# A new order of the gate stage, a split weight rounding, and the hidden rounding as 16-bit floats with an offset on ScalarE

## The diff under test

It reorders the gate stage, splits the rounding of a weight tile into three pieces, moves two weight loads ahead of the second barrier, and moves the rounding of `hq` from VectorE to ScalarE.

In the gate stage the chains of a group's first two tiles (`tile_chain(i0)`, `tile_chain(i0 + 1)`) run beside its output product. The chains of the other two (`late`, `late + 1`) run in the next iteration: one ahead of its q evictions, one behind the second of them. Their transposes stand behind the q products 3 and 6. The load of x for group j + 1 stands ahead of the stores of group j - 1. `xqb` has two buffers instead of one, `amx` four instead of two.

`hq` was rounded by adding and subtracting 12582912 into bf16; now ScalarE adds 1536 and writes FP16, and the second product starts from an offset term: -1536 times the column sums of the second weights (`corr`). The sums come from 64 matmuls with a matrix of ones at pipeline steps 4 to 19; four matmuls per token chunk put the term into PSUM.

```diff
 # sync (DMA queue), gate stage
-            for j in range(1, NC2 + 1):
-                if j < NC2:
-                    xt_load(j)
-                for i in range(4 * (j - 1), 4 * j):
-                    x2_store(i)
...
+            for j in range(NC2 + 1):
+                if j + 1 < NC2:
+                    xt_load(j + 1)
+                if j == NC2:
+                    e.wait_ge(s_qmm, 64)
+                    for n in range(4):
+                        cols = slice(n * 1024, (n + 1) * 1024)
+                        e.dma_start(out=w1q[:, :, cols],
+                                    in_=w1q_d[:, cols].rearrange("(c p) h -> p c h", p=128)).then_inc(s_w1l[n], 16)
+                    e.wait_ge(s_gmm, 64)
+                    for n in range(4):
...
+                if j >= 1:
+                    for i in range(4 * (j - 1), 4 * j):
+                        x2_store(i)
...
 # TensorE, gate stage
                             mm.then_inc(s_mm, 1)
+                            if j >= 2 and k == 0 and fo in (3, 6):
+                                quantised_transpose(4 * (j - 2) + (2 if fo == 3 else 3))
...
-                        if tl >= 2:
-                            quantised_transpose(i - 2)
+                    quantised_transpose(4 * (j - 1))
                 if j < NC2:
...
                 if j >= 1:
-                    quantised_transpose(4 * j - 2)
-                    quantised_transpose(4 * j - 1)
+                    quantised_transpose(4 * (j - 1) + 1)
...
 # ScalarE and VectorE, gate stage (VectorE shown)
             for j in range(NC2 + 1):
+                late = 4 * (j - 2) + 2
+                if j >= 2:
+                    tile_chain(late)
                 if j < NC2:
                     for fo in range(8):
...
+                        if j >= 1:
+                            gav_low(8 * (j - 1) + fo)
...
+                        if j >= 2 and fo == 1:
+                            tile_chain(late + 1)
...
                     o_evict(i0)
-                    for tl in range(3):
-                        o_evict(i0 + tl + 1)
-                        tile_chain(i0 + tl)
+                    o_evict(i0 + 1)
+                    tile_chain(i0)
+                    o_evict(i0 + 2)
+                    tile_chain(i0 + 1)
+                    o_evict(i0 + 3)
...
-                if j >= 1:
-                    tile_chain(4 * j - 1)
-                if j < NC2:
-                    for pr in range(8):
-                        n = 8 * j + pr
-                        v.wait_ge(s_gah, n + 1)
-                        if j >= 1:
-                            v.wait_ge(s_omm, 8 * j)
-                        v.scalar_tensor_tensor(out=gav_l[:, pr, :], in0=gav_h[:, pr, :], scalar=-1.0,
-                                               in1=gT[:, pr, :], op0=OP.mult, op1=OP.add).then_inc(s_gal, 1)
...
 # ScalarE: the evictions of the transposes
+                        if j >= 2 and fo in (3, 6):
+                            quantised_evict(late + (0 if fo == 3 else 1))
...
 # VectorE, first stage: the three pieces of a weight tile's rounding, and where they stand
-            def ternary_item(n):
-                k = 0 if n < 8 else 1
+            def ternary_above(n):
...
+            def ternary_below(n):
...
+            def ternary_join(n):
+                own.wait()
...
+                if 0 <= i - TERN0 - 1 < 16:
+                    ternary_join(i - TERN0 - 1)
...
+                        ternary_above(i - TERN0)
                     v.wait_ge(s_kexp, i + 1)
...
+                        ternary_below(i - TERN0)
...
-                if 0 <= i - TERN0 < 16:
-                    ternary_item(i - TERN0)
...
 # TensorE, third stage
+                    for tl in range(2):
+                        for half in range(2):
+                            t.matmul(out=po2[tl][:, half * 512:(half + 1) * 512], lhsT=off33[:, :],
+                                     rhs=corr[:, half * 512:(half + 1) * 512], start=True, stop=False)
...
+                if 4 <= p < 20:
...
+                    for s in (2 * (p - 4), 2 * (p - 4) + 1):
+                        for half in range(2):
+                            mm = t.matmul(out=po2[0][0:33, half * 512:(half + 1) * 512], lhsT=ones33[:, :],
+                                          rhs=w2q[:, s, half * 512:(half + 1) * 512],
+                                          start=(s == 0), stop=(s == 31))
...
 # VectorE, third stage
+                if p == 20:
+                    v.wait_ge(s_csum, 1)
+                    own.done(v.tensor_copy(out=corr[0:1, :], in_=po2[0][0:1, :]))
+                    own.done(v.tensor_copy(out=corr[32:33, :], in_=po2[0][32:33, :]))
+                    own.wait()
+                    v.scalar_tensor_tensor(out=corr[32:33, :], in0=corr[32:33, :], scalar=-1.0,
+                                           in1=po2[0][32:33, :], op0=OP.mult, op1=OP.add).then_inc(s_corr, 1)
-                q = p - (LP - 2)
-                if 0 <= q < NP:
-                    v.wait_ge(s_ml, q + 1)
-                    if q >= 4:
-                        v.wait_ge(s_w2, 2 * (q - 3))
-                    v.tensor_scalar(out=hq[:, q % 4, :, :], in0=Y[:, q % RP, :, :].rearrange("p t b -> p b t"),
-                                    scalar1=MAGIC, scalar2=-MAGIC, op0=OP.add, op1=OP.add).then_inc(s_rd, 1)
...
 # ScalarE, third stage, behind centre_tap(2 * p + 1)
+                q = p - (LP - 2)
+                if 0 <= q < NP:
+                    a.wait_ge(s_ml, q + 1)
+                    if q >= 4:
+                        a.wait_ge(s_w2, 2 * (q - 3))
+                    a.activation(out=hq[:, q % 4, :, :], in_=Y[:, q % RP, :, :].rearrange("p t b -> p b t"),
+                                 func=AF.Identity, bias=c1536[:, 0:1], scale=1.0).then_inc(s_rd, 1)
```

More of the change, by code:

```diff
@@ L97, in build_nc @@
         ceps = sbg("ceps", [128, 1])
-        cmagic = sbg("cmagic", [128, 2])
+        cmagic = sbg("cmagic", [128, 1])
+        c1536 = sbg("c1536", [128, 1])
         zpad = sbg("zpad", [128, 8])
@@ L180, in build_nc @@
         st3 = sb2("st3", [128, 2, 8])
-        xqb = sb2("xqb", [128, D], BF16)
+        xqb = sb2("xqb", [128, 2, D], BF16)
         xqs = sb2("xqs", [128, 2, 8, 128], BF16)
-        amx = sb2("amx", [128, 2, 4])
+        amx = sb2("amx", [128, 4, 4])
         pr5 = [ps2(f"pr{n}", [128, 512]) for n in range(5)]
@@ L203, in build_nc @@
         Y = sb3("Y", [128, RP, 256, 2])
-        hq = sb3("hq", [128, 4, 2, 256], BF16)
+        hq = sb3("hq", [128, 4, 2, 256], FP16)
+        corr = sb3("corr", [33, D], FP16)
+        ones33 = sb3("ones33", [128, 33], FP16)
+        off33 = sb3("off33", [33, 128], FP16)
         mx = sb3("mx", [128, 4, 256, 2])
@@ L256, in build_nc @@
         s_xqs = [sem("s_xqs0"), sem("s_xqs1")]
-        s_ivs = [sem("s_ivs0"), sem("s_ivs1")]
+        s_ivs = [sem(f"s_ivs{n}") for n in range(4)]
         s_w1l = [sem(f"s_w1l{n}") for n in range(4)]
@@ L267, in build_nc @@
             sem(n) for n in ("s_cm", "s_ct", "s_am", "s_rec", "s_fc", "s_dg", "s_bc", "s_sc", "s_ml", "s_rd"))
+        s_c33, s_csum, s_corr = sem("s_c33"), sem("s_csum"), sem("s_corr")
         s_po0, s_w2, s_fev, s_fsq, s_g, s_fst, s_fap, s_ow = (
@@ L400, in sync_program @@
                 w_load(n)
-            for j in range(1, NC2 + 1):
-                if j < NC2:
-                    xt_load(j)
-                for i in range(4 * (j - 1), 4 * j):
-                    x2_store(i)
[L406 to L409, removed]
+            for j in range(NC2 + 1):
[9 more added lines that the diff above has]
+                    for n in range(4):
+                        e.dma_start(out=w2q[:, 8 * n:8 * (n + 1), :],
+                                    in_=w2q_d[n * 1024:(n + 1) * 1024, :].rearrange("(s p) d -> p s d", p=128)
+                                    ).then_inc(s_w2l[n], 16)
+                if j >= 1:
+                    for i in range(4 * (j - 1), 4 * j):
+                        x2_store(i)
+                        if i + 2 < NT:
+                            xr_load(i + 2)
+                        if i >= 1:
+                            quantised_store(i - 1)
             quantised_store(NT - 1)
@@ L415, in sync_program @@
                 e.wait_ge(s_xqs[b], 256)
-                e.wait_ge(s_ivs[b], 256)
             for b in range(4):
+                e.wait_ge(s_ivs[b], 128)
                 e.wait_ge(s_w2ld[b], 96)
@@ L432, in sync_program @@
             chunk_load(0)
[L433 to L436, removed]
             chunk_load(1)
[L438 to L441, removed]
             residual_load(0)
@@ L481, in gpsimd_program @@
                     g.dma_start(out=xntl_d[i + 1], in_=xtl[:, b, :]).then_inc(s_xst[b], 16)
-                n = i - TERN0
+                n = i - TERN0 - 1
                 if 0 <= n < 16:
@@ L638, in tensor_program @@
                             mm.then_inc(s_mm, 1)
+                            if j >= 2 and k == 0 and fo in (3, 6):
```

(77 more changed lines are left out.)

8 lines of the change are left out of this document (4 added, 4 removed).

## The computation

```python
def bit_linear(x, w):                     # act_quant: 8 bits per token, weight_quant: -1, 0, 1
    return einsum('bsd,hd->bsh', act_quant(x), weight_quant(w))

def attn(x):                              # linear attention, 16 heads of 64
    q, k, v = split(x @ Wq + bq), split(x @ Wk + bk), split(x @ Wv + bv)
    q, k = elu(q) + 1, elu(k) + 1
    a = einsum('bhsd,bhde->bhse', q, einsum('bhsd,bhse->bhde', k, v))
    return (sigmoid(x @ Wg + bg) * merge(a)) @ Wo + bo

def ffn(x):
    h = bit_linear(x, w1)                 # 1024 -> 4096
    h = silu(depthwise_conv1d(h, taps=3, bias=True))
    return bit_linear(h, w2)              # 4096 -> 1024

x = x + layernorm(attn(layernorm(x)))
x = x + layernorm(ffn(layernorm(x)))
```

## The kernel as it stood

| what | before |
|---|---|
| median of 3 runs | 3660.6 us (3657.49 to 3813.01) |
| profiled execution, its own time | 3650.8 us |
| its span on the slowest core | 3649.2 us |
| TensorE busy (matmuls) | 2857.5 us, 78% |
| VectorE busy | 2001.8 us, 55% |
| ScalarE busy | 1290.5 us, 35% |
| GpSimd busy | 555.7 us, 15% |
| 100 to 500 us: TensorE busy, granted clock | 385.42 of 400 us, 0.98 |
| 1290 to 1700 us: the same | 279.86 of 410 us, 0.84 |
| 2700 to 3100 us: the same | 355.06 of 400 us, 0.99 |
| 2700 to 3100 us: VectorE, ScalarE busy | 357.08, 205.46 of 400 us |

### Profiler output for the unedited kernel

How to read it: one execution, slowest core, us unless ns; L and a number is a source line. 1 busy time by engine, 2 the same in 40 slices (tenths; PEclk the granted TensorE clock), 3 DMA queues, 4 the chain that set the end, 5 groups by cost and what they waited for, 6 DMA issues and landing times.

```text
span 3649.2 us, 47507 instructions; the slowest of 8 cores (3624.9 to 3649.2 us)
## 1 busy us (share of the span) xinstructions
PE 2857.5 (78%) x15660; PEld 1491.7 (41%) x15660; DVE 2001.8 (55%) x3523; ACT 1290.5 (35%) x1833; POOL 555.7 (15%) x618
## 2 busy tenths in 40 slices
PE   3999998896995775939395866852788889888887
PEld 1455444443442332414142332321455555555553
DVE  3445677653424233231414132243889889888885
ACT  3652222231323222221313132232445545545453
POOL 0111111110000000000000000000124434433445
PEclk9999999998997897969697887976999999999999
DMA  8662334303202112040502122126010110100101
GB/s 214 227 217 80 135 122 155 116 35 115 88 5 46 32 35 47 21 61 4 78 1 59 23 44 38 35 49 130 31 39 32 47 46 32 62 31 32 62 24 47
DMA packets 139459, 245.99 MB, mean 67 GB/s; under 512 B 62032, under 2 KB 88656, under 8 KB 137168
## 3 DMA queue, kind: packets, MB, share of 16 engines
q1 hardware_dynamic: 131664, 217.77, 22.6%
q0 software_dynamic: 7552, 25.18, 1.8%
HBM read 175.79 MB, written 67.13 MB: 67 GB/s over the span
## 4 chain that ended last, share of the span: by engine, by line
PE 41%; DVE 21%; issue 14%; DMA 10%; ACT 8%; SPq 2%; POOL 2%; DVEq 1%; ACTq 0%; POOLq 0%
PE pr L635 18%; PE ph L681 5%; DMA inv<-amx 5%; PE po L652 5%; PE pk L554 4%; PE pv L554 4%; DMA xl_b<-xntl 3%; DVE ph L1188 3%; DVE hb L1183 3%; DVE Y L1197 2%; PE po2a L695 2%; DVE hq L1243 2%; PE po2b L695 2%; POOL st L289 1%; ACT ph L883 1%
## 5 line engine op out<-in xcount | busy, mean ns | idle before, releaser
L681 PE MATMUL ph<-xqT,w1q_s 128*128 128x258 bf16 x4096 | 553.8, 278 | 124.3 <-DVE Y L1197 93.5
L681 PEld LDWEIGHTS ph<-xqT,w1q_s 128*128 128x128 fp8e4 x4096 | 394.5, 99 | 319.4 <-issue 198.1
L883 ACT ACTIVATE ph<-hb,cbcol,w1col 128x256 f32<-128x256 f32 x512 | 289.9, 566 | 546.9 <-DVE hb L1183 546.0
L289 POOL TENSOR_TENSOR st<-st,cst 128x1 f32<-128x1 f32 x96 | 80.7, 841 | 1875.3 <-DVE st L283 1863.4
L695 PE MATMUL po2a<-w2q_s,hq 128*128 128x512 fp8e4 x1024 | 307.9, 382 | 15.8 <-ACT ff L894 13.0
L520 POOL TENSOR_TENSOR Y<-Y,sc2B 128x512 f32<-128x512 f32 x256 | 306.4, 1227 | 78.7 <-ACT sc2B L929 78.5
L695 PE MATMUL po2b<-w2q_s,hq 128*128 128x512 fp8e4 x1024 | 307.9, 383 | 0.0
L1197 DVE SCALAR_TENSOR_TENSOR Y<-hb,w2col,ph 128x256 f32<-128x256 f32 x512 | 246.5, 481 | 71.5 <-DVE ph L1188 42.2
L1088 DVE TENSOR_TENSOR ot<-po,boB 128x512 f32<-128x512 f32 x64 | 42.7, 688 | 416.0 <-PE po L652 414.3
L1188 DVE SCALAR_TENSOR_TENSOR ph<-hb,w0col,ph 128x256 f32<-128x256 f32 x512 | 244.6, 478 | 4.0 <-ACT ph L883 3.6
L635 PE MATMUL pr<-xh_b,wq_h 128*128 128x512 f16 x512 | 133.7, 408 | 140.6 <-DMA xl_b<-xntl 111.1
(11 more groups left out here) (183 smaller groups left out, 4709.2 us busy)
## 6 DMA issues: line engine op xcount, KB each, us to landing
qstage<-w1t SPq DMA_DIRECT2D x16, 2048.0 KB, 9.7
qstage<-w2t SPq DMA_DIRECT2D x16, 2048.0 KB, 10.2
xin<-x SPq DMA_DIRECT2D x32, 512.0 KB, 12.2
xr<-x SPq DMA_DIRECT2D x32, 512.0 KB, 4.1
x<-xr SPq DMA_DIRECT2D x32, 512.0 KB, 7.4
x2in<-x SPq DMA_DIRECT2D x16, 1024.0 KB, 4.9
out<-x2in SPq DMA_DIRECT2D x32, 512.0 KB, 5.0
xqT<-xqt SPq DMA_DIRECT2D x16, 516.0 KB, 4.4
```

The source lines that it names most:

```text
L681: mm = t.matmul(out=ph[g % 3][:, 0:258], lhsT=w1q[:, c, s * 128:(s + 1) * 128], rhs=xqT[:, k % 2, c, :], start=(c == 0), stop=(c == 7))
L883: a.activation(out=ph[g % 3][:, 0:256], in_=hb[:, g % 4, 1:257], func=AF.Identity, bias=cbcol[:, s:s + 1], scale=wcol[1][:, s:s + 1]).then ...
```

## Measured

Run time went down by 9.1%.

The changed kernel takes 3327.44 us (median of 4 executions; 3659.05 us before): a ratio of 0.9094, 95% interval 0.9076 to 0.9112, about 332 us less. The profiled execution took a span of 3323.6 us on its slowest core (3649.2 us before).

What follows compares the result with a forecast made beforehand. TensorE was taken to set the gate stage's pace while idling 407.8 us there. Gate stage 295, clock 40, last-stage load wait 30 and hidden rounding 40 made 405 us off 3660.6: 3250 us predicted, range 3140 to 3350.

Steps and rivals of the forecast that it cites:

- The wait for the next x load vanishes: Gate stage: asking for the next x before the stores removes TensorE's load wait of 111.1 us.
- The chains are hidden behind the next group's q products, but for one chain of about 16 us per group: Gate stage: moved chains hide most other waits, leaving 7 x 16 = 112 us new idling; net gain about 295 us.
- The load wait of 30.3 us at the last stage goes: Last stage: with weights loaded ahead of the barrier, the load wait of 30.3 us goes, counted as 30 us.
- The clock gives 40 us in the gate stage: Gate stage: perhaps 40 us more from TensorE's clock, 0.84 in 1290 to 1700 us, 0.99 where it idles little.
- Nothing from the weight rounding: First stage: the weight rounding change counted as nothing, since TensorE is nearly always busy there.
- The hidden rounding gives about half of the 93.5 us of waits: Last stage: ScalarE takes 161.7 us of rounding off VectorE; half the right-tap waits go, less offset matmuls: 40 us.
- The slower case that the forecast named: Gate idling only moves with held query evictions, and 161.7 us of rounding on ScalarE delays centre taps: about 3790 us; chance 0.02.

## Afterwards

### Why the prediction was right in its mechanism and off in its terms

The main cause of the 9.1% is the order of the gate stage: with that order alone the old kernel fell to 0.9329 of its time, 245 of the 332 us. Splitting the weight rounding gave about 65 us (with it in one piece again the new kernel stood at 0.9273 in place of 0.9094), moving the hidden rounding about 23 us (0.9157 when put back). The forecast of 3250 us, range 3140 to 3350, held the 3327 us by luck, because errors of its sum worked against each other: the weight rounding, which it counted as nothing, gave 60 us, and with that rounding in one piece the new kernel took about 3390 us, outside the range.

- *The wait for the next x load vanishes.* Right. With nothing but that load moved ahead of the stores the old kernel fell to 0.9657, 125 us; the wait of 111.1 us was down to 4.7 us and no other wait inside the stage rose by over 1 us.
- *The chains are hidden behind the next group's q products, but for one chain of about 16 us per group, 112 us in all.* Right in kind, and near in size. Per group TensorE still stops about 14 us at the transposes of the last tile and 6.6 us at the fourth output tile: up to the last group 128.7 us in all (82.8 + 45.9). The first stop is in part only an order on ScalarE: the chain was done 8 us earlier, but the eviction that frees the transposes' bank stood behind two more q evictions.
- *The load wait of 30.3 us at the last stage goes.* This is the step that failed, with the silence on the last group. In the last iteration no q products follow, so the two chains that were moved into it stand bare (18.8 and 18.9 us). The weight loads that were pulled forward keep SyncE's queue busy for 43.4 us and hold up the stores of the transposed tiles, so that TensorE waits 43.9 and 28.3 us for the last two chains; with the loads back behind the barrier it waited 16.5 and 16.8 us. And the first product still waits 21.3 us, for the scales of the first chunk: they are loaded only once the last stores have landed. From its last attention product on, TensorE idles 140.6 us, where the old kernel idled 95.2 us. The forecast's sum leaves there at most some 26 us: two waits that it did not name (3.8 and 6.3 us) and one of its seven chains of 16. So nearly all of the 115 us by which the gate stage fell short of the forecast stand at its end. As a whole the early loads gained nothing that can be measured: 0.9119 without them, 0.9094 with them, intervals overlapping.
- *The clock gives 40 us in the gate stage.* Right: the same matmuls took 1128.5 us busy before and 1094.5 after, 34 us, at a mean granted clock of 0.83 and 0.89. Where a wait is followed by a fall of the clock, it costs its own length and then 1.7 to 2.6 us in matmuls at 1.2 GHz before the clock is back at 2.4 GHz. The Trainium skill, "TensorE: Matmul & The Clock Gate", in the section on the clock gate, says that the array falls to half its clock when it idles and is released by activity; the trace agrees (420 ns against 216 ns per matmul of 512 columns).
- *Nothing from the weight rounding, since TensorE is nearly always busy there.* Wrong, by 60 us of span. A busy share of nearly all was read from 100 to 500 us, while 24.6 of the 37.6 us that TensorE waited for the eviction of the v product (14 times) stand behind 500 us; the trace of before listed that wait and the forecast did not use it. Each wait was short (at most 4.0 us), but behind ten of the fourteen the clock fell too and cost 1.7 to 2.5 us each, 19 us by the timeline; 23 us of busy time went with the 37 us of idling.
- *The hidden rounding gives about half of the 93.5 us of waits, less a little for the offset matmuls: 40 us.* The first half was nearly right: with the offset term left out, the move took 40.5 us off the last stage, where some 47 were expected. The price was mis-sized: some 7 us were allowed, and the term costs 18.4 us. It adds 26.2 us to the busy time of TensorE, which is busy for 987 of the stage's 1098 us and so sets the pace; only 7.7 us of that fall into time in which it had stood idle. The slower case that the forecast named, ScalarE delaying the taps, did not come: TensorE's wait for the right tap fell from 93.5 to 39.7 us.

In sum, besides the clock: 326 us of idling were to go in the gate stage and at its end, 211 went; nothing was to come from the first stage, 60 us came; 40 us were to come from the last, 21 came.

### What to carry to other kernels

Moving a latency chain behind the next iteration's work hides it in every iteration but the last, so price the last one by itself, and look at what else was pushed into it: loads pulled forward there stand, in the same queue, ahead of the very stores that the end waits for. When one part of the work leaves the engine that is busiest, count what the replacement adds to the engine that comes next; an exact correction by matmuls is paid for the most part in full once TensorE sets the pace (18.4 of 26.2 us here). And read short waits of TensorE by their number as well as by their sum, because most of those here (ten of fourteen) also cost about 2 us at the lower clock.

### What the runs showed of the hardware

- Even a short stop can lower the clock: in the first stage before the change, behind a wait of 2.34 us for the v product's eviction, the next sixteen matmuls of 512 columns began 5.13 us before the seventeenth (496.45 to 501.58), against 3.45 us for sixteen at 2.4 GHz (501.58 to 505.04). Ten of that wait's fourteen stops did so; behind four (1.55, 1.83, 1.89 and one of 2.35 us) the matmuls went on at 2.4 GHz.
- Stores come late behind bulk loads in one queue: the eight loads of 8 MB of weights took SyncE 43.4 us to issue, the 256 KB store behind them was issued at 2135.62 us and landed 21.8 us later, and ScalarE stood still for it 28.4 us. Without the loads the stall was gone, though the stores still took 13.5 to 21.6 us to land. The Trainium skill, "DMA: Bandwidth & Descriptors", in "Queues, rings and completion order", says that the descriptors of one queue are consumed in ring order on each DMA engine. No run here tests that by itself: this store was issued after the weights had landed (the last by 2134.6 us), so what held it up is the order of issue.
- The rounding of 128x512 values takes 748 ns on ScalarE (a strided read, a bias from a column, a 16-bit result), where the Silu in place over the same buffer takes 615 ns; the runs do not tell which of the three costs the difference.
